# Scaling the eight tiles of h: 32 ScalarE operations become eight VectorE operations with a broadcast factor

**Profile.** The page is one execution under the profiler, slowest core; times in us unless marked ns, Lnnn a source line. Parts: engine busy times, 40 slices in busy tenths (PEclk is TensorE's granted clock), DMA queues, the critical chain, the costliest instruction groups (busy, mean ns, idle before and its releaser), DMA issues.

```text
span 148.7 us, 2168 instructions
## 1 busy us (share of the span) xinstructions
PE 142.8 (96%) x734; PEld 118.6 (80%) x734; DVE 110.0 (74%) x156; ACT 84.3 (57%) x150; POOL 26.1 (18%) x40
## 2 busy tenths in 40 slices
PE   5999999999999999999999999999999979999992
PEld 2299999889888888788888888877888858888882
DVE  1001799779997992699999877979883779399753
ACT  2001479596988963745396863358999994700000
POOL 2000001243132000000000000007972039500000
DMA  3799999999987400000000000003999909995145
GB/s 74 244 348 420 409 409 398 402 392 382 347 329 213 169 4 0 0 0 0 0 0 0 4 0 0 0 0 33 131 134 136 130 7 173 181 191 165 56 158 212
DMA packets 12508, 23.24 MB, mean 156 GB/s; under 512 B 1616, under 2 KB 5968, under 8 KB 12496
## 3 DMA queue, kind: packets, MB, share of 16 engines
q1 hardware_dynamic: 6048, 17.57, 31.6%
q0 software_dynamic: 5872, 5.25, 23.8%
q10 hardware_dynamic: 576, 0.27, 0.9%
HBM read 16.79 MB, written 2.10 MB: 127 GB/s over the span
## 4 chain that ended last, share of the span: by engine, by line
PE 86%; DMA 6%; SPq 4%; issue 2%; DVE 0%
PE bank L1106 27%; PE bank L1107 26%; PE bank L1108 26%; DMA staged<-w 6%; PE bank L1213 3%; SPq L358 2%; PE bank L1154 1%; PE bank L1138 1%; PE bank L1227 1%; SPq L363 1%; PE bank L1310 1%; SPq L353 0%; PE bank L1323 0%; SPq L371 0%; DVE staged L961 0%
## 5 line engine op out<-in xcount | busy, mean ns | idle before, releaser
L413 POOL DMA_DIRECT2D staged<-x x8 | 10.4, 1479 | 56.8 <-ACT staged L553 56.7
L726 DVE TENSOR_TENSOR y_lo<-bank,y_hi 128x512 fp32r<-128x512 f32 x8 | 5.5, 687 | 17.0 <-ACT y_hi L466 17.0
L1106 PE MATMUL bank<-y_hi,wd_hi 128*128 128x256 f32 (+1 forms) x52 | 17.2, 330 | 0.0
L1107 PE MATMUL bank<-y_lo,wd_hi 128*128 128x256 f32 (+1 forms) x52 | 16.8, 324 | 0.0
L1108 PE MATMUL bank<-y_hi,wd_lo 128*128 128x256 f32 (+1 forms) x52 | 16.8, 324 | 0.0
L1138 PEld LDWEIGHTS bank<-x,staged 128*128 128x128 f32 x96 | 11.0, 193 | 2.4 <-issue 2.3
L1106 PE MATMUL bank<-x1s_hi,w_hi 128*128 128x512 f32 x32 | 12.6, 393 | 0.0
L1107 PE MATMUL bank<-x1s_lo,w_hi 128*128 128x512 f32 x32 | 12.5, 391 | 0.0
L1108 PE MATMUL bank<-x1s_hi,w_lo 128*128 128x512 f32 x32 | 12.5, 390 | 0.0
L1138 PE MATMUL bank<-x,staged 128*128 128x128 f32 x96 | 11.4, 278 | 0.6 <-DMA staged<-w 0.6
L466 ACT ACTIVATE y_hi<-bank 128x512 fp32r<-128x512 f32 x8 | 4.7, 589 | 12.4 <-PE bank L1138 10.5
(11 more groups left out here) (166 smaller groups left out, 385.0 us busy)
## 6 DMA issues: line engine op xcount, KB each, us to landing
staged<-w SPq DMA_DIRECT2D x18, 512.0 KB, 9.4
staged<-x POOLq DMA_DIRECT2D x8, 256.0 KB, 7.9
staged<-staged POOLq DMA_DIRECT2D x8, 256.0 KB, 6.8
x<-xT SPq DMA_DIRECT2D x7, 256.0 KB, 7.0
out<-staged SPq DMA_DIRECT2D x7, 256.0 KB, 2.0
staged<-wd SPq DMA_DIRECT2D x2, 512.0 KB, 9.5
staged<-worg SPq DMA_DIRECT2D x2, 512.0 KB, 9.5
staged<-down SPq DMA_DIRECT2D x2, 512.0 KB, 9.1
```

What stands on the lines that cost most here:

```text
L413: pool.dma_start(by_batch(total[h][m]), half_x1(h, m), accum_op=ALU.add).then_inc(added[h][m], 16)
L726: return nc.vector.tensor_tensor(out_lo, value, f32(hi), ALU.subtract)
L1106: nc.tensor.matmul(acc, s_hi, m_hi, start=first, stop=False, skip_group_check=on_top)
L1107: nc.tensor.matmul(acc, s_hi, m_lo, start=False, stop=False, skip_group_check=on_top)
```

**Old kernel.**

| | us |
|---|---|
| median of 3 runs | 151.17 |
| lowest, highest | 150.59, 151.65 |
| the profiled execution's own time | 150.4 |
| span of its trace | 148.7 |
| TensorE busy | 142.8 (96%) |
| VectorE busy | 110.0 (74%) |
| ScalarE busy | 84.3 (57%) |
| GpSimd busy | 26.1 (18%) |

**Reference program.**

```python
base = einsum('bsi,oi->bso', c, W_org)
q = einsum('bi,ki->bk', c.mean(axis=1), Wq)
coeffs = softmax(einsum('bk,ek->be', q, lora_keys) / sqrt(128))
h = einsum('bsi,eir->bser', c, lora_down)            # 8 experts of rank 64
delta = einsum('be,bser,ero->bso', coeffs, h, lora_up)
x = x + base + delta
```

**Patch.**

`scale_h` leaves ScalarE, where it was four operations of 128x128 for a tile of h (one for each batch element, with a scale per partition). It is now one VectorE `tensor_tensor` of 128x512 for a tile, whose second operand is the coefficient column of the four batch elements, broadcast over their 128 tokens. One semaphore becomes eight, one for each tile. In ScalarE's order `round_acts("P4")` moves ahead of the roundings for the first `up` products, and `copy_p7` follows those directly. In VectorE's order the eight operations are put between the others, from just after S2 and S4 to just before the low part of `up` P2.

```diff
--- before.py
+++ after.py
@@ -296,7 +296,7 @@
         p1_copied, p7_copied = sem("p1_copied"), sem("p7_copied")
         d0_ready, v_ready, w_ready = sem("d0_ready"), sem("v_ready"), sem("w_ready")
         added = [[sem(f"added{h}_{m}") for m in range(KT)] for h in range(HALVES)]
-        h_scaled = sem("h_scaled")
+        h_scaled = [[sem(f"h_scaled{h}_{t}") for t in range(KT)] for h in range(HALVES)]
         up_s_summed, up_sums_hi, up_sums_lo = sem("up_s_summed"), sem("up_sums_hi"), sem("up_sums_lo")
         up_t_summed, up_acts_hi, up_acts_lo = sem("up_t_summed"), sem("up_acts_hi"), sem("up_acts_lo")
         up_summed = sem("up_summed")
@@ -588,27 +588,14 @@
                 nc.scalar.activation(exps[:, :], score_ps, ACT.Exp, scale=SCORE_SCALE, bias=exp_bias[:, 0:1],
                                      accum_out=exp_sum[:, 0:1]).then_inc(exp_ready, 1)
 
-            def scale_h(h, t):
-
-                act.wait_ge(coeffs_ready, 1)
-                if h:
-                    act.wait_ge(product_done, products_to["P3"] + t + 1)
-                    act.wait_ge(acts_lo, acts_at["P3", CK - 1])
-                else:
-                    act.wait_ge(d0_ready, t + 1)
-                src, out = (bank[LOWER[t]], c_raw[1][:, t, :]) if h else (d0_sb[t], d0_sb[t])
-                for b in range(HB):
-                    cols = slice(S * b, S * (b + 1))
-                    last = nc.scalar.activation(out[:, cols], src[:, cols], ACT.Copy,
-                                                scale=coeffs[:, t, HB * h + b:HB * h + b + 1])
-                last.then_inc(h_scaled, 1)
-
             def round_up_acts(product):
 
                 if product in UP_T_SUMS:
                     act.wait_ge(up_t_summed, UP_T_SUMS[product])
                 else:
-                    act.wait_ge(h_scaled, {"P1": CK, "P2": KT, "P3": 2 * KT}[product])
+                    h, c = {"P1": (0, 0), "P2": (0, 1), "P3": (1, 1)}[product]
+                    for k in range(CK):
+                        act.wait_ge(h_scaled[h][c * CK + k], 1)
                 taken_from = {"P1": "P2", "P2": "P6", "P6": "P5", "P3": "P3", "P7": "P7", "P4": "P4", "P5": "P4"}[product]
                 act.wait_ge(product_done, products_to[taken_from] + KT)
                 nc.scalar.activation(up_acts_of[product][0], up_values[product], ACT.Copy).then_inc(up_acts_hi, 1)
@@ -698,22 +685,16 @@
             copy_v(2)
             round_acts("P3", 1)
             copy_v(3)
-            scale_h(0, 0)
             copy_w(0)
             round_up_sums(0)
             copy_w(1)
             round_up_sums(1)
             copy_w(2)
-            scale_h(0, 1)
             copy_w(3)
-            round_up_acts("P1")
-            scale_h(0, 2)
-            scale_h(0, 3)
-            round_up_acts("P2")
             for k in range(CK):
                 round_acts("P4", k)
-            for t in range(KT):
-                scale_h(1, t)
+            round_up_acts("P1")
+            round_up_acts("P2")
             for m in range(KT):
                 copy_p7(m)
             for product in UP_PRODUCTS[2:]:
@@ -869,6 +850,18 @@
                 nc.vector.tensor_tensor(d0_sb[m], bank[product_banks["P2"][m]][:, :], p1_sb[m], ALU.add)\
                     .then_inc(d0_ready, 1)
 
+            def scale_h(h, t):
+
+                dve.wait_ge(coeffs_ready, 1)
+                if h:
+                    dve.wait_ge(product_done, products_to["P3"] + t + 1)
+                    dve.wait_ge(acts_lo, acts_at["P3", CK - 1])
+                else:
+                    dve.wait_ge(d0_ready, t + 1)
+                src, out = (bank[LOWER[t]][:, :], c_raw[1][:, t, :]) if h else (d0_sb[t], d0_sb[t])
+                factors = coeffs[:, t, HB * h:HB * (h + 1)].unsqueeze(2).to_broadcast([P, HB, S])
+                nc.vector.tensor_tensor(by_batch(out), by_batch(src), factors, ALU.mult).then_inc(h_scaled[h][t], 1)
+
             def combine_up(name):
 
                 out, a, b, op = {"S1": (up_a22, up_a21, up_a22, ALU.add), "S3": (up_a21, up_a11, up_a21, ALU.subtract),
@@ -890,10 +883,13 @@
                 out, a, b = {"P5": (up_t1, h12, h11), "P6": (up_t2, h22, up_t1), "P7": (up_t3, h22, h12),
                              "P4": (up_t4, h21, up_t2)}[product]
                 if product == "P5":
-                    dve.wait_ge(h_scaled, KT + CK)
+                    for h in range(HALVES):
+                        for k in range(CK):
+                            dve.wait_ge(h_scaled[h][k], 1)
                     dve.wait_ge(acts_lo, acts_at["P5", CK - 1])
                 elif product == "P6":
-                    dve.wait_ge(h_scaled, 2 * KT)
+                    for k in range(CK, KT):
+                        dve.wait_ge(h_scaled[1][k], 1)
                     dve.wait_ge(up_acts_lo, UP_ACTS["P1"])
                 elif product == "P4":
                     dve.wait_ge(up_acts_lo, UP_ACTS["P2"])
@@ -1067,13 +1063,21 @@
             low_acts("P3", 1)
             for name in ("S2", "S4"):
                 combine_up(name)
+            scale_h(0, 0)
             low_up_sums(0)
+            scale_h(0, 1)
             subtract_tile("T4", 0)
             subtract_tile("T4", 1)
             low_up_sums(1)
-            low_up_acts("P1")
+            scale_h(0, 2)
+            scale_h(1, 0)
+            scale_h(0, 3)
+            scale_h(1, 1)
             low_acts("P4", 0)
             low_acts("P4", 1)
+            scale_h(1, 2)
+            low_up_acts("P1")
+            scale_h(1, 3)
             low_up_acts("P2")
             for product in ("P5", "P6", "P7", "P4"):
                 subtract_up(product)
@@ -1264,9 +1268,9 @@
             def free_up_bank(product, m):
 
                 if product == "P1":
-                    pe.wait_ge(h_scaled, KT + m + 1)
+                    pe.wait_ge(h_scaled[1][m], 1)
                 elif product == "P7":
-                    pe.wait_ge(h_scaled, KT + CK + m + 1)
+                    pe.wait_ge(h_scaled[1][CK + m], 1)
                 elif product == "P6":
                     pe.wait_ge(up_summed, up_sum_at["P1", 0, m])
                 elif product == "P5":
```

**Outcome.** The kernel now needs 1.2% less time.

The changed kernel takes 149.3 us (median of 4 runs, 149.2 to 149.45), the kernel before, run beside it, 151.1 us (4 runs: 150.59, 151.04, 151.17, 151.65). The ratio is 0.9881, 95% interval 0.9845 to 0.9916: 1.2% faster. The range of the prediction ended at 149.4, a little above it. Timed again with more runs, the ratio is 0.991 (0.9885 to 0.9934): 149.29 against 150.59 us. Single runs scatter: of the 29 of the kernel before in that second comparison, 24 took 150.27 to 150.79 us and five took 151.46 to 151.80.

The account below looks back on a forecast made before the run. The prediction took TensorE to set the end where the change acts, its matmuls back to back from 98 us but for one hole. Sum: 151.17 - 1.04 - 0.08 = about 150.05 us; predicted 150.1 us, range 149.4 to 150.9.

Parts of the forecast that it names:

- the hole belonged to ScalarE's order: Before P4's first matmul: the 1.04 us hole comes from ScalarE's copies of P7 starting at 120.40, behind 4.22 us of scalings.
- VectorE could take the work without delaying TensorE: VectorE gets eight operations of 0.68 us, about 5.5 us; P4's low part is done near 115.5, wanted at 120.0.
- The size of the hole: Before P4's first matmul: 1.04 us of hole goes, plus 0.08 us by which that matmul is longer.
- The starting point: The time of the kernel before, 151.17 us, from which the forecast subtracted its gains.
- No more can come from here: Rest of the span on TensorE: matmuls already back to back, so no gain beyond 1.04 and 0.08 us.

**Why the prediction was right on the mechanism and too high on the time.**

The main cause of the gain is one hole on TensorE. Before the first matmul of product P4 it stood still until ScalarE had copied the first tile of P7 out of its PSUM bank, and ScalarE began that copy at 120.40 us, behind sixteen small scalings, though the last matmul of P7 had started at 119.78. In the changed kernel the copy starts at 116.55 and P4 follows P7 by 0.23 us in place of 1.43. With the first matmul 0.08 us shorter that is 1.28 us, and the kernels differ by 1.30 us when timed with 12 and 29 runs (149.29 and 150.59 us). The forecast was 150.1 us, range 149.4 to 150.9; 149.3 was measured.

- **That the hole belonged to ScalarE's order, although the profile called it "issue": right.** With all scalings left on ScalarE, and those of each tile of half 1 followed by the copy of one tile of P7, the kernel took 149.23 us. With all scalings on VectorE and only the copies held back until P7 was complete, it took 150.27 us.
- **That VectorE could take the work without delaying TensorE: right.** One broadcast multiply took 0.68 us, as the forecast had it. The low part of P4's activations was forecast for 115.5 us and came at 115.78, in a trace that runs 0.36 us later than the one before already ahead of the change; that of the first up product was forecast for 117.3 and came at 117.52. The Trainium skill, VectorE: DVE Perf Modes, "The TRN2 errata", gives (N+151)/0.96 ns for a float32 `tensor_tensor` add, 691 ns for 512 elements. The traces agree within 2%: 680 to 686 ns for a multiply, also with a broadcast factor and with a source in PSUM.
- **The size of the hole: too small, 1.12 us forecast, 1.28 measured.** The forecast took the 1.04 us of idle time that the row printed, plus 0.08. That idle time is counted from the end of the last matmul's record, which is 0.39 us long, while matmuls start every 0.23 us. Measured from start to start, the delay is 1.43 - 0.23 = 1.20 us, plus 0.08. The forecast also took the first copy for 0.6 us long; behind the scalings these copies took 0.71 to 0.75, which is part of the hole.
- **The starting point: too high by 0.58 us, the larger of the two errors that put the time below the range.** The forecast subtracted from 151.17 us, a median of three runs that spread over 1.06 us, and arrived at 150.05, with a range down to 149.4. The median of 29 runs is 150.59. Of the 0.75 us between 150.05 and the measured 149.3, 0.58 lie here and 0.16 in the size of the hole: 150.59 - 1.28 = 149.31. A sign of it stood in the table: the profiled execution of the same kernel had taken 150.4 us, less than all three runs.
- **"No more can come from here": no run contradicts it.** With scalings of half 1 back on ScalarE, and half 0 alone on VectorE, the kernel took 149.26 us: once the hole is closed, the place of the scalings is indifferent within 0.1 us. From the last matmul of P7 to the last of the kernel the traces show 25.98 us before and 24.67 or 24.68 in the four traces with the hole closed, so beside the 1.28 us there is 0.03. What makes one run in six of the kernel before a microsecond longer was not looked into. The changed kernel has such runs too (151.42 and 151.80 us among 12), so the change did not remove their cause.

ScalarE was late because sixteen small operations stood ahead of the copies. The sixteen scalings of 128x128 from PSUM took 4.00 us from the start of the first to the start of the copy, 250 ns each. The four copies of 128x512 behind them stood 0.48 us apart: four times the columns in less than twice the time. By a line through these two, an estimate, some 0.17 us of the 0.25 do not depend on the size. The Trainium skill, VectorE: DVE Perf Modes, "The TRN2 errata", prices a ScalarE operation of FD elements from PSUM at 172 + FD cycles of 1.2 GHz. For 128 elements that is 250 ns, and the trace agrees. For 512 it is 570 ns, where the trace has 0.48 us from copy to copy, so there the measurement decides.

The order is what turned this into a loss. In the kernel before, the copies of P7 stood behind the scalings although the last matmul of their first tile had started at 115.70, 4.7 us before the copy did. With each copy moved in between two groups of four scalings, and no other change, the first copy started at 117.38 and the hole was gone. The Trainium skill, PSUM — Partial Sum Buffer, "Engine vs sequencer instructions", says that ScalarE's queue is strictly first in, first out. The traces agree: ScalarE ran the copies where the program put them in both orders.

**What to carry to other kernels.**

When the bottleneck engine has one hole, ask which instruction of another engine empties or fills the buffer that it takes next, and what stands in front of that instruction in its queue. Reordering that queue can be worth as much as moving work to another engine: here one call moved into the loop before it gave the same 1.3 us as a rewrite of the scaling. Size a hole on TensorE from start to start of its matmuls, as the idle time that the profile prints is counted from the end of a record that is longer than the step. And before you subtract it from a median of three, look at how far those three lie apart.

**What the runs showed that was not expected.**

A wait for a semaphore that ScalarE released was printed as "issue" in two traces, of the kernel before (1.04 us) and of the changed kernel with its copies of P7 held back (0.78 us), each time with the copy that released it visible just before. The first matmul after such a hole was 0.47 us long in both, against 0.39, and the next one started 0.30 or 0.31 us after it, against 0.23. And with the scalings of half 1 still on ScalarE ahead of the copies, the 2.1 us by which they moved forward, once those of half 0 had left, closed a hole of 1.28 us completely, with the copy starting 1.9 us before the first matmul of P4.
